# Key-side sine products of the rotary embedding moved from VectorE to GpSimd, with new instruction orders on every engine

**Trace summary.** How to read it: one execution, slowest core, us unless ns; L and a number is a source line. 1 busy time by engine, 2 the same in 40 slices (tenths; PEclk the granted TensorE clock), 3 DMA queues, 4 the chain that set the end, 5 groups by cost and what they waited for, 6 DMA issues and landing times.

```text
span 191.1 us, 4581 instructions; the slowest of 8 cores (189.1 to 191.1 us)
## 1 busy us (share of the span) xinstructions
PE 178.1 (93%) x1578; PEld 150.2 (79%) x1578; DVE 159.5 (83%) x515; ACT 127.5 (67%) x383; POOL 18.0 (9%) x45
## 2 busy tenths in 40 slices
...
DMA packets 5397, 12.84 MB, mean 67 GB/s; under 512 B 461, under 2 KB 3327, under 8 KB 4863
## 3 DMA queue, kind: packets, MB, share of 16 engines
...
HBM read 11.24 MB, written 0.26 MB: 60 GB/s over the span
## 4 chain that ended last, share of the span: by engine, by line
PE 57%; DVE 29%; issue 8%; ACT 3%; POOL 2%; DVEq 0%; ACTq 0%
PE ps L916 51%; DVE ssq L744 4%; PE ps L919 4%; DVE qk_sum L713 3%; DVE bufA L619 3%; PE ps L923 2%; DVE bufB L619 2%; DVE bufC L619 2%; DVE ge L772 2%; POOL rstd L406 1%; DVE xn L653 1%; DVE xT L782 1%; DVE stats L645 1%; DVE hT L782 1%; ACT bufB L524 1%
## 5 line engine op out<-in xcount | busy, mean ns | idle before, releaser
L578 ACT ACTIVATE qkT<-ps,small 128x256 f32<-128x256 f32 x64 | 25.1, 481 | 13.4 <-PE ps L916 13.4
L916 PE MATMUL ps<-m_w,qkT 128*128 128x128 f32 x256 | 30.8, 275 | 0.0
L916 PE MATMUL ps<-wqkv,hT 128*128 128x512 f32 x48 | 25.8, 646 | 4.2 <-DVE hT L670 3.2
L916 PEld LDWEIGHTS ps<-m_w,qkT 128*128 128x128 f32 x256 | 29.6, 192 | 0.0
L524 ACT ACTIVATE bufB<-ps,ssq 128x128 f32<-128x128 f32 x64 | 28.6, 471 | 0.5 <-DVE ssq L745 0.5
L916 PE MATMUL ps<-x_hi,m_w_hi 128*128 128x256 f32 x64 | 19.1, 298 | 0.0
L916 PE MATMUL ps<-x_lo,m_w_hi 128*128 128x256 f32 x64 | 17.9, 279 | 0.0
L916 PE MATMUL ps<-x_hi,m_w_lo 128*128 128x256 f32 x64 | 17.8, 279 | 0.0
L916 PEld LDWEIGHTS ps<-wqkv,hT 128*128 128x128 f32 x48 | 8.1, 196 | 11.2 <-issue 7.9
L405 POOL TENSOR_SCALAR rstd<-meanvar 128x1 f32<-128x1 f32 (+1 forms) x14 | 3.9, 276 | 110.8 <-DVE meanvar L624 110.8
L524 ACT ACTIVATION_READ_ACCUMULATOR bufB<-ps,ssq 128x1 f32 x64 | 13.8, 216 | 0.0
...
## 6 DMA issues: line engine op xcount, KB each, us to landing
...
```

The source lines that it names most:

```text
L578: last = nc.scalar.activation(hbuf[:, s, a % 2, 2 * t + i, :], bank[:, 1 - t, S * i:S * (i + 1)], ACT.Relu, bias=m_b1[:, a, 2 * t + i:2 * ...
L916: return nc.tensor.matmul(out, a, b, start=start, stop=stop, skip_group_check=shared)
```

**Old kernel.**

| | value |
|---|---|
| median of 3 runs | 192.87 us (192.77 to 193.02) |
| the profiled execution's own time | 192.97 us |
| its span, slowest core | 191.1 us |
| TensorE matmul busy | 178.1 us (93%) |
| VectorE busy | 159.5 us (83%) |
| ScalarE busy | 127.5 us (67%) |
| GpSimd busy | 18.0 us (9%) |
| chain that ended last | TensorE 57%, VectorE 29%, issue 8%, ScalarE 3%, GpSimd 2% |

**Task.**

```python
def rotate_half(x):
    x1, x2 = jnp.split(x, 2, axis=-1)
    return jnp.concatenate([-x2, x1], axis=-1)

q = l2norm(q) * qs
k = l2norm(k) * ksc
q = q * cos * scale + rotate_half(q) * sin * scale
k = k * cos / scale + rotate_half(k) * sin / scale
o = local_attention(q, k, v)          # window of 64, softmax
x = x + o @ wo
h = layernorm(shift_token(x)) @ w1 + b1
a, g = jnp.split(h, 2, axis=-1)
x = x + (a * gelu(g)) @ w2 + b2       # depth 2
```

**Patch.** The eight beats `sin.*.*.1` (two sequences, two depths, two tiles; keys) leave the list of VectorE and enter that of GpSimd, which runs the same 128x512 f32 product with the same operands; `turn_s` of the keys waits for GpSimd in place of VectorE. The sines of q stay on VectorE. The orders of all four engines are rewritten. On VectorE `b.hxb` stands ahead of `a.cos.0.0.0` and `w.tab.1`; on GpSimd `w.bqs`, which waits for the load `small`, stands ahead of `w.band`, which also issues the load of `m_w1_hi`, and both loads of the experts' second weights (`load_w2`) stand earlier. No arithmetic is added or removed. Of the lists of TensorE, VectorE and ScalarE only the first lines are shown.

```diff
--- before.py
+++ after.py
@@ -51,67 +51,66 @@
     "PE": """
-        b.warm.0 b.warm.1 b.warm.2 b.warm.3 a.turn_x a.qk.0.0.0 a.qk.0.0.1 b.warm.4 b.warm.5 b.warm.6 b.turn_x a.qk.0.1.0 a.qk.0.1.1 b.qk.0.0.0 b.qk.0.0.1
-        a.v.0.0 b.warm.7 b.fw_q b.warm.8 a.turn_c.0.0.1 b.warm.9 a.v.0.1 b.warm.10 a.turn_c.0.0.0 a.turn_s.0.0.1 b.warm.11 a.turn_s.0.0.0 a.turn_c.0.1.1
...
+        b.warm.0 a.turn_x b.warm.1 b.warm.2 a.qk.0.0.1 a.qk.0.0.0 b.warm.3 a.qk.0.1.0 b.turn_x b.warm.4 b.warm.5 a.qk.0.1.1 b.warm.6 b.qk.0.0.1 b.warm.7
+        b.warm.8 a.v.0.0 b.warm.9 b.qk.0.0.0 b.warm.10 b.warm.11 b.fw_q a.turn_c.0.0.0 a.turn_s.0.0.0 a.v.0.1 b.warm.12 a.turn_c.0.0.1 b.warm.13
...
     "DVE": """
-        a.momx a.xn a.hxb b.momx b.xn w.tab.0 w.tab.1 a.cos.0.0.0 a.red.0.0 b.hxb a.sin.0.0.0 a.unit.0.0 a.cos.0.1.0 a.red.0.1 a.cos.0.0.1 a.sin.0.1.0
-        a.unit.0.1 a.sin.0.0.1 a.sin.0.1.1 a.cos.0.1.1 b.fw_norm b.red.0.0 a.max.0.0.1 a.max.0.0.0 b.sin.0.0.0 b.cos.0.0.0 b.unit.0.0 a.max.0.1.1 b.sin.0.0.1
-        b.cos.0.0.1 b.red.0.1 b.cos.0.1.0 b.sin.0.1.0 a.scale.0.0.1 a.max.0.1.0 a.scale.0.0.0 b.unit.0.1 a.scale.0.1.1 b.max.0.0.1 a.scale.0.1.0 b.cos.0.1.1
-        b.sin.0.1.1 b.max.0.0.0 b.scale.0.0.1 b.fw_unit b.max.0.1.0 b.scale.0.0.0 a.h2.0.0 b.max.0.1.1 a.lnm.0.0 a.h2.0.1 b.scale.0.1.0 a.nrm.0.0 a.lnm.0.1
...
+        a.momx a.xn a.hxb b.momx b.xn w.tab.0 a.red.0.0 b.hxb a.cos.0.0.0 w.tab.1 a.sin.0.0.0 a.cos.0.1.0 a.red.0.1 a.unit.0.0 a.sin.0.1.0 a.unit.0.1
+        a.cos.0.0.1 a.cos.0.1.1 b.red.0.0 b.fw_norm a.max.0.0.0 b.cos.0.0.0 b.unit.0.0 b.sin.0.0.0 a.max.0.1.1 b.cos.0.0.1 a.max.0.0.1 b.red.0.1 b.cos.0.1.0
+        b.sin.0.1.0 a.max.0.1.0 a.scale.0.0.1 a.scale.0.0.0 a.scale.0.1.1 b.unit.0.1 b.max.0.0.1 b.cos.0.1.1 a.scale.0.1.0 b.max.0.0.0 w.split_up.7 b.fw_unit
+        b.max.0.1.0 w.split_up.0 b.scale.0.0.0 b.scale.0.0.1 a.h2.0.0 b.max.0.1.1 a.lnm.0.0 a.h2.0.1 b.scale.0.1.0 a.lnm.0.1 a.nrm.0.0 b.scale.0.1.1 a.nrm.0.1
...
     "Activation": """
-        a.hx a.sq.0.0.0 a.xt a.sq.0.0.1 b.hx a.rs.0.0 a.sq.0.1.0 b.xt a.sq.0.1.1 a.rs.0.1 a.v.0.0 b.fw_sq a.v.0.1 b.sq.0.0.1 b.sq.0.0.0 a.tq.0.0.1 a.tq.0.0.0
-        a.tq.0.1.0 a.tq.0.1.1 b.fw_rs b.rs.0.0 a.exp.0.0.1 b.sq.0.1.1 a.exp.0.0.0 b.sq.0.1.0 b.v.0.0 a.exp.0.1.1 b.rs.0.1 b.tq.0.0.1 b.tq.0.0.0 b.v.0.1
...
+        a.hx a.sq.0.0.1 a.xt a.sq.0.0.0 b.hx b.xt a.sq.0.1.1 a.sq.0.1.0 a.rs.0.0 b.sq.0.0.1 a.v.0.0 a.rs.0.1 b.fw_sq a.tq.0.0.0 a.v.0.1 b.sq.0.0.0 a.tq.0.0.1
+        b.rs.0.0 b.sq.0.1.0 a.tq.0.1.0 a.tq.0.1.1 b.fw_rs a.exp.0.0.0 b.sq.0.1.1 a.exp.0.1.1 b.v.0.0 a.exp.0.0.1 b.rs.0.1 b.tq.0.0.1 b.tq.0.0.0 a.exp.0.1.0
...
     "Pool": """
-        a.rsx b.rsx w.band a.lnr.0.0 a.lnr.0.1 w.bqs b.lnr.0.0 b.lnr.0.1 a.lnr.1.0 a.lnr.1.1 b.lnr.1.0 b.lnr.1.1 a.rsy.0 a.rsy.1 w.load_w2.0 b.rsy.1 b.rsy.0
-        b.cm.1 a.cm.1 w.load_w2.1 b.cm.0 a.cm.0
+        a.rsx b.rsx w.bqs w.band a.sin.0.0.1 a.sin.0.1.1 b.sin.0.0.1 b.sin.0.1.1 a.lnr.0.0 a.lnr.0.1 b.lnr.0.0 w.load_w2.0 b.lnr.0.1 a.sin.1.0.1 a.sin.1.1.1
+        b.sin.1.0.1 b.sin.1.1.1 a.lnr.1.0 w.load_w2.1 a.lnr.1.1 b.lnr.1.0 b.lnr.1.1 a.rsy.0 a.rsy.1 b.rsy.0 b.rsy.1 b.cm.0 a.cm.0 a.cm.1 b.cm.1
     """,
 }
 
@@ -418,6 +417,13 @@
                     j = TILES * s + a
                     pool.wait_ge(*after("DVE", s, "momy", a))
                     root(rstd[:, j:j + 1], meanvar[:, j, 1:2], 1e-5, ALU.add).then_inc(*done("Pool", s))
+                if name == "sin":
+                    pool.wait_ge(*after("DVE", W, "tab", a))
+                    pool.wait_ge(*after("DVE", s, "unit", a, t))
+                    tab = tab_sin[:, a, t, 1].rearrange("p (a n) -> p a n", a=2).unsqueeze(1).to_broadcast([P, HEADS, 2, DIM_HEAD // 2])
+                    halves = bufB[:, j, heads_of(1)].rearrange("p h (a n) -> p h a n", a=2)
+                    nc.gpsimd.tensor_tensor(bufA[:, j, heads_of(1)].rearrange("p h (a n) -> p h a n", a=2), halves[:, :, ::-1], tab, ALU.mult
+                                            ).then_inc(*done("Pool", s))
                 if name == "band":
                     pool.wait_ge(loaded["tables"], 16)
                     nc.gpsimd.tensor_copy(bandb[:].rearrange("p t n -> p (t n)"), table["band"]).then_inc(*done("Pool", s))
@@ -718,23 +724,24 @@
                     link(newton(ssq[:, j], qk_n[:, j], newt[:, j]))
                     vt(bufB[:, j, heads_of(1)], bank[:, 2 * t + 1, :].rearrange("p (h n) -> p h n", n=DIM_HEAD),
                        ssq[:, j, heads_of(1)].unsqueeze(2).to_broadcast([P, HEADS, DIM_HEAD]), ALU.mult).then_inc(*ready)
-                if name in ("cos", "sin"):
+                if name == "cos":
                     dve.wait_ge(*after("DVE", W, "tab", a))
                     if k == 0:
                         dve.wait_ge(*after("Activation", s, "sq", a, t, 0))
-                        raw_qk = bank[:, 2 * t, :].rearrange("p (h n) -> p h n", n=DIM_HEAD)
+                        source = bank[:, 2 * t, :].rearrange("p (h n) -> p h n", n=DIM_HEAD)
                     else:
                         dve.wait_ge(*after("DVE", s, "unit", a, t))
-                        raw_qk = bufB[:, j, heads_of(1)]
-                    if name == "cos":
-                        vt(bufC[:, j, heads_of(k)], raw_qk, tab_cos[:, a, t, k].unsqueeze(1).to_broadcast([P, HEADS, DIM_HEAD]), ALU.mult
-                           ).then_inc(*ready)
-                    else:
-                        dve.wait_ge(*after("DVE", s, "red", a, t))
-                        tab = tab_sin[:, a, t, k].rearrange("p (a n) -> p a n", a=2).unsqueeze(1).to_broadcast([P, HEADS, 2, DIM_HEAD // 2])
-                        halves = raw_qk.rearrange("p h (a n) -> p h a n", a=2)
-                        vt(bufA[:, j, heads_of(k)].rearrange("p h (a n) -> p h a n", a=2), halves[:, :, ::-1], tab, ALU.mult
-                           ).then_inc(*ready)
+                        source = bufB[:, j, heads_of(1)]
+                    vt(bufC[:, j, heads_of(k)], source, tab_cos[:, a, t, k].unsqueeze(1).to_broadcast([P, HEADS, DIM_HEAD]), ALU.mult
+                       ).then_inc(*ready)
+                if name == "sin":
+                    dve.wait_ge(*after("DVE", W, "tab", a))
+                    dve.wait_ge(*after("Activation", s, "sq", a, t, 0))
+                    dve.wait_ge(*after("DVE", s, "red", a, t))
+                    tab = tab_sin[:, a, t, 0].rearrange("p (a n) -> p a n", a=2).unsqueeze(1).to_broadcast([P, HEADS, 2, DIM_HEAD // 2])
+                    halves = bank[:, 2 * t, :].rearrange("p (h a n) -> p h a n", h=HEADS, a=2)
+                    vt(bufA[:, j, heads_of(0)].rearrange("p h (a n) -> p h a n", a=2), halves[:, :, ::-1], tab, ALU.mult
+                       ).then_inc(*ready)
                 if name == "max":
                     h = k
                     dve.wait_ge(*after("PE", s, "sim", a, t))
@@ -1002,7 +1009,7 @@
                             pe.wait_ge(*after("Activation", s, "v", a, t))
                         pe.wait_ge(*after("DVE", s, "cos", a, t, k))
                     else:
-                        pe.wait_ge(*after("DVE", s, "sin", a, t, k))
+                        pe.wait_ge(*after("Pool" if k else "DVE", s, "sin", a, t, k))
                     part = (bufC if name == "turn_c" else bufA)[:, j, heads_of(k)].rearrange("p a b -> p (a b)")
                     for i in range(4):
                         last = turn_onto(bank[:, 2 * t + k, i * P:(i + 1) * P], part[:, i * P:(i + 1) * P],
```

More of the change, by code:

```diff
@@ L53 @@
     "PE": """
-        b.warm.0 b.warm.1 b.warm.2 b.warm.3 a.turn_x a.qk.0.0.0 a.qk.0.0.1 b.warm.4 b.warm.5 b.warm.6 b.turn_x a.qk.0.1.0 a.qk.0.1.1 b.qk.0.0.0 b.qk.0.0.1
-        a.v.0.0 b.warm.7 b.fw_q b.warm.8 a.turn_c.0.0.1 b.warm.9 a.v.0.1 b.warm.10 a.turn_c.0.0.0 a.turn_s.0.0.1 b.warm.11 a.turn_s.0.0.0 a.turn_c.0.1.1
-        a.turn_s.0.1.1 a.turn_c.0.1.0 b.warm.12 a.turn_s.0.1.0 a.sim.0.0 a.sim.0.1 b.qk.0.1.1 b.v.0.0 b.warm.13 b.qk.0.1.0 b.turn_c.0.0.1 b.turn_c.0.0.0
-        b.turn_s.0.0.1 b.turn_s.0.0.0 b.v.0.1 b.sim.0.0 a.turn_p.0.0.1 b.turn_c.0.1.0 b.turn_s.0.1.0 a.turn_p.0.0.0 a.turn_p.0.1.1 a.pv.0.0 a.turn_p.0.1.0
@@ L58 @@
[L58 to L73, removed]
@@ L74 @@
-        b.attend_out b.out.7
+        b.warm.0 a.turn_x b.warm.1 b.warm.2 a.qk.0.0.1 a.qk.0.0.0 b.warm.3 a.qk.0.1.0 b.turn_x b.warm.4 b.warm.5 a.qk.0.1.1 b.warm.6 b.qk.0.0.1 b.warm.7
+        b.warm.8 a.v.0.0 b.warm.9 b.qk.0.0.0 b.warm.10 b.warm.11 b.fw_q a.turn_c.0.0.0 a.turn_s.0.0.0 a.v.0.1 b.warm.12 a.turn_c.0.0.1 b.warm.13
+        a.turn_c.0.1.1 a.turn_c.0.1.0 a.turn_s.0.1.1 a.turn_s.0.1.0 a.turn_s.0.0.1 b.qk.0.1.0 a.sim.0.0 a.sim.0.1 b.qk.0.1.1 b.v.0.0 b.turn_c.0.0.1
+        b.turn_s.0.0.1 b.turn_c.0.0.0 b.turn_s.0.0.0 b.v.0.1 b.sim.0.0 a.turn_p.0.0.0 a.turn_p.0.1.1 a.turn_p.0.0.1 b.turn_c.0.1.0 b.turn_s.0.1.0 a.pv.0.0
@@ new lines @@
+        b.turn_c.0.1.1 b.turn_s.0.1.1 a.turn_p.0.1.0 b.sim.0.1 a.pv.0.1 a.fw_turn.0 a.wo.0.0 a.wo.0.1 b.turn_p.0.0.0 b.turn_p.0.0.1 a.ln.0.0 a.fw_up.0
```

(55 more changed lines are left out.)

14 lines of the change are left out of this document (12 added, 2 removed).

**Effect.** The kernel now needs 1.2% more time.

The changed kernel takes 195.36 us (195.08 to 195.42) beside 192.94 us for the kernel before: 1.0121 times the time, 95% interval 1.0103 to 1.0138. It is slower by 2.4 us, outside the range predicted.

What follows compares the result with a forecast made beforehand. VectorE with ScalarE was taken to bind between 30 and 105 us, TensorE behind 120 us. Credits of 1.5 and 0.7 us, less 0.6 us, made 192.9 - 1.6 = 191.3 us, range 189.0 to 193.6.

Steps and rivals of the forecast that it cites:

- What binds: Between 30 and 105 us VectorE binds together with ScalarE, VectorE busy 14.50, 14.54 and 14.09 of 15 us.
- The size of the moved product: Each key sine product, 686 ns on VectorE, was estimated at 1.1 to 1.8 us on GpSimd.
- The gain from a lighter VectorE: Taking eight products, 5.4 us, off VectorE was credited with about 1.5 us of TensorE's holes in the stack.
- The shorter wait of TensorE at 15.8 us: TensorE's early 2.56 us wait for the second sequence's copy, now ahead of a cosine and a table: 0.7 us credited.
- The collisions of the two engines: VectorE and GpSimd hold each other up when working side by side: 0.6 us taken back from the gain.
- the rival: Eight long GpSimd sines each hold VectorE about 1 us, 8 us back for 5.4: 194.5 us; chance of slower 0.26.
- The later arrival of the sine: The sine comes 0.5 to 1.1 us later after the scaled keys, covered by VectorE's other beats and the other sequence.

**Why the prediction was wrong.**

The prediction was 191.3 us, faster by 1.6 us; measured were 195.36 us against 192.94, slower by 2.4 us. The main cause of the outcome is that the sine products on GpSimd hold up VectorE: a VectorE instruction with both operands in SBUF (the on-chip memory that holds the keys and the tables) that starts while such a product runs doesn't finish before it. In the changed kernel's trace an instruction of 16 columns lasts 0.95 us in place of 0.17, and cosine products last 1.76 us in place of 0.69; the excess is 4.2 us on an engine from which about 4.9 us had been taken. With each product replaced by two writes of the same region, which read nothing and last 1.09 us in place of 1.27 (the sine half of the rotation is then left out), and with everything else as changed, the kernel took 189.8 us: the products cost 5.6 us more than the writes, of which the shorter length explains 1.4 us if it counts in full.

Point by point:

- What binds. That VectorE binds between 30 and 105 us was right so far as the runs show: eight further products on GpSimd that nobody waits for, which lengthened VectorE's instructions by 3.9 us in the old orders, made the kernel 3.1 us slower. But it doesn't bind alone: taking some 4.9 us off it gave 1.9 us.
- The size of the moved product. 1.1 to 1.8 us was estimated for it on GpSimd; unheld it took 1.27 us, and 1.58 or 1.79 us where it was itself held by a VectorE product. Right.
- The gain from a lighter VectorE, put at 1.5 us of the idle time that TensorE had in the local-attention stack. With the writes in place of the products the time was 1.9 us below the same orders with the sines on VectorE (189.8 against 191.6 us). The size was nearly right, but it is only there without the hold.
- The shorter wait of TensorE at 15.8 us for the second sequence's copy, put at 0.7 us. It shrank from 2.56 to 0.99 us. The new orders alone, with the sines left on VectorE, took 191.6 us, 1.4 us below before, twice the term. On cores with an undisturbed clock they gain nothing to speak of: 189.1 us before on the one core with a clock of 0.999, 188.7 to 189.8 us with the new orders, where all eight cores had 0.999 or more. The prediction had no term for the clock. The gain is that the other seven cores, at 0.990 or 0.991 and 190.1 to 191.1 us before, no longer lose their clock. So the reason given for the term, the wait by itself, is not what paid. That the shorter wait is what kept the clock wasn't isolated by a run.
- The collisions of the two engines, taken back at 0.6 us. This is the step that failed. The row for them was there: a one-column product on GpSimd took 1.08 us beside a VectorE product with two operands in SBUF, against a mean of 0.61 us. The prediction read from it that the two engines hold each other up, but its sum gave that 0.6 us, with no working, and left the long GpSimd products that hold VectorE to the rival. The runs give 5.6 us for it: 192.9 us before, 191.6 with the new orders alone, 189.8 with the lighter VectorE and no holds, 195.4 with the holds. (These are steps between runs, so that they add up is no check of them.)
- The rival, by which eight holds of about 1 us bring back 8 us for the 5.4 taken away and the time is 194.5 us. Its mechanism was right. Its terms give another time than it stated: 192.9 + 8 - 5.4 = 195.5 us. That this lies beside the measured 195.4 is luck, as both terms were too large: five products held VectorE, for 0.63 to 1.09 us, and the other three, beside reductions and instructions that read PSUM, held it for less than 0.05 us. Its balance was wrong too: 4.2 us of holds against 4.9 us of relief would come out as a small gain. But an excess and a relief were not worth the same. Where the granted clock was 0.998 or more, the cores spanned 191.0 to 191.8 us in the changed kernel and 186.6 to 188.1 us with the writes, so 4.2 us of holds cost about 3.9 us on every core (medians of 191.5 and 187.6 us), while taking the sines off VectorE in the same orders gave 1.6 us per core (medians of 189.2 and 187.6 us). The holds' full price shows early: on core 1, at a clock of 1.000 in both, the third tile's keys are scaled 12.5 us after the first's in the changed kernel, and 10.7 us after with the writes, for two holds of 1.9 us. Why the relief is worth less than half its length no run shows.
- The clock, which the prediction put at nothing. In the profiled execution of the changed kernel seven cores with a clock of 0.998 or more spanned 191.0 to 191.8 us, and the one with 0.991 spanned 193.6 us. TensorE had idled 0.88 and 0.79 us on it for the cosines of the first keys, which the two holds before 24 us had made late; in the same orders with all sines on VectorE the second of these waits was 0.32 us and the first was absent, and all cores kept 0.997 or more. The same twelve transposes took 1.47 us on a core that kept its clock and 2.77 us on the one that lost it:

```profile
24.06 1.47 PE L930 MATMUL ps<-ident,bufA 128*128 128x128 f32 x12
```

```profile
23.90 1.31 PE L930 MATMUL ps<-ident,bufC 128*128 128x128 f32 x8 [0.79 <-DVE bufC L625]
25.01 2.77 PE L930 MATMUL ps<-ident,bufA 128*128 128x128 f32 x12
```

With the writes in place of the products all cores kept 0.999 or more and spanned 186.6 to 188.1 us. So of the 5.5 us between the slowest cores (193.6 against 188.1 us) about 4 are on every core, and the rest is the core that lost its clock. The waits alone don't decide it: the cores that kept their clock idled 0.88 and 0.80 us at the same place. What picks the core stays open.

The later arrival of the sine as such is not the cause. Idle products that nobody waits for, of the same shape, made the kernel before 3.1 us slower, and the new orders with the sines on VectorE 5.8 us slower. Nor is it the move as such in any order: in the old orders the sines on GpSimd made no difference (1.0007, interval 0.9990 to 1.0024), with 2.65 us of holds, four of six on an instruction of four columns, and only 0.20 us of them before 30 us. Nor are the new orders, which with the sines on VectorE took 191.6 us.

The Trainium skill, in SBUF — State Buffer, section Who interferes with whom, states that a VectorE instruction with two inputs in SBUF contends with a GpSimd instruction that reads SBUF, and not with one that only writes it. The traces agree on both halves: 4.2 us of lengthened instructions beside products that read, none beside the writes of 0.52 us. The same section calls the port pair that the two engines share an exclusive lock and states that the order of issue, not the shape of the operation, decides who blocks. This case's trace agrees, with 0.95 us for 0.17 on VectorE when GpSimd was first, and 1.79 us for 1.27 on GpSimd when VectorE was.
